# A two-layer graph network: a search on the chip and a table of edges in place of one set of scatters, in reordered stages

**Profile.** The page is one execution under the profiler, slowest core; times in us unless marked ns, Lnnn a source line. Parts: engine busy times, 40 slices in busy tenths (PEclk is TensorE's granted clock), DMA queues, the critical chain, the costliest instruction groups (busy, mean ns, idle before and its releaser), DMA issues. The chain is left out here.

```text
span 1752.5 us, 17375 instructions
## 1 busy us (share of the span) xinstructions
PE 1062.1 (61%) x3323; PEld 505.0 (29%) x3323; DVE 1107.5 (63%) x1742; ACT 724.6 (41%) x1130; POOL 1326.8 (76%) x1007
## 2 busy tenths in 40 slices
PE   0476666666675757666444440688856566566655
PEld 0133223222232322245434340233322222222221
DVE  2879787988887888859676762244443444434342
ACT  0455555556555555535444442233323223232321
POOL 5877787778788787507788887688888888888886
PEclk9877767676776677665555555566677777776775
DMA  2354445454454545322111121122222122222220
GB/s 57 89 136 118 128 116 132 125 134 125 123 135 113 141 107 147 83 81 48 43 37 43 37 52 20 31 49 45 44 49 42 42 48 42 49 42 49 42 49 16
DMA packets 108868, 131.73 MB, mean 75 GB/s; under 512 B 70456, under 2 KB 80671, under 8 KB 108856
## 3 DMA queue, kind: packets, MB, share of 16 engines
q1 hardware_dynamic: 60856, 99.94, 21.4%
q0 software_dynamic: 48000, 31.66, 10.1%
HBM read 67.72 MB, written 64.20 MB: 75 GB/s over the span
## 5 line engine op out<-in xcount | busy, mean ns | idle before, releaser
L477 POOL DMA_INDIRECT xe<-in_x_dram,idx_now x400 | 563.3, 1408 | 163.1 <-issue 126.0
L495 POOL DMA_INDIRECT node_table<-h1e,lidx x200 | 247.1, 1236 | 121.7 <-DVE h1e L1001 61.1
L512 POOL DMA_INDIRECT cat<-node_table,sidx x200 | 270.3, 1352 | 65.6 <-issue 58.4
L522 POOL DMA_INDIRECT out_dram<-res,fidx x200 | 245.2, 1226 | 69.4 <-issue 51.2
L1191 PE MATMUL psum_all<-h1t,wc_bh 64*96 64x500 f32 x200 | 147.3, 826 | 120.7 <-ACT c1t L582 120.7
L1091 DVE TENSOR_TENSOR fill<-fill,g3t 64x500 f32<-64x500 f32 x50 | 33.7, 674 | 290.1 <-ACT g3t L685 290.1
L1191 PE MATMUL psum_all<-h1t,wc_h 64*96 64x500 f32 x200 | 136.9, 771 | 100.5 <-ACT h1t L574 80.0
L1287 PE MATMUL psum_all<-ident,cat 125*96 125x125 f32 x200 | 52.0, 415 | 177.2 <-DMA cat<-node_table,sidx 177.2
L1159 PE MATMUL psum_all<-c1t,wc 96*64 96x500 f32 x400 | 152.5, 817 | 0.0
L582 ACT ACTIVATE c1t<-psum_all,bc 96x500 f32<-96x500 f32 x200 | 125.9, 666 | 55.6 <-PE psum_all L1191 55.2
L559 ACT ACTIVATE n_sq<-h1n 125x1024 f32<-125x1024 f32 x50 | 52.8, 1057 | 225.7 <-DVE h1n L803 225.7
(11 more groups left out here) (149 smaller groups left out, 2295.8 us busy)
## 6 DMA issues: line engine op xcount, KB each, us to landing
xn<-in_x_dram SPq DMA_DIRECT2D x50, 480.0 KB
node_table<-h1n SPq DMA_DIRECT2D x50, 480.0 KB
out_dram<-resn SPq DMA_DIRECT2D x50, 480.0 KB
same<-same_dram SPq DMA_DIRECT2D x50, 250.0 KB, 3.3
xe<-in_x_dram,idx_now POOLq DMA_INDIRECT x400
decay<-decay_dram SPq DMA_DIRECT2D x50, 127.0 KB
node_table<-h1e,lidx POOLq DMA_INDIRECT x200, 2.7
cat<-node_table,sidx POOLq DMA_INDIRECT x200, 3.0
```

Source lines behind the costliest of these rows:

```text
L477: pool.indirect_dma_start(out=xe[s][:, g, :], out_offset=None, in_=x, in_offset=bass.IndirectOffsetOnAxis(ap=idx_now[s][:, g:g + 1], axis= ...
L495: pool.indirect_dma_start(out=node_table, out_offset=bass.IndirectOffsetOnAxis(ap=lidx[slot][:, j:j + 1], axis=0), in_=h1e[slot][:, j, :], ...
L512: pool.indirect_dma_start(out=cat[s][:, j, 0:D], out_offset=None, in_=node_table, in_offset=bass.IndirectOffsetOnAxis(ap=sidx[s][:, j:j + ...
L522: pool.indirect_dma_start(out=out, out_offset=bass.IndirectOffsetOnAxis(ap=fidx[s][:, j:j + 1], axis=0), in_=res[s][:, j, :], in_offset=No ...
```

**Old kernel.**

| what | value |
|---|---|
| median of three runs | 1748.34 us (1745.43 to 1749.8) |
| profiled execution, its time and span | 1754.25 us, 1752.5 us |
| instructions | 17375 |
| PE busy | 1062.1 us (61%) |
| DVE busy | 1107.5 us (63%) |
| ACT busy | 724.6 us (41%) |
| POOL (GpSimd) busy | 1326.8 us (76%) |
| first gathers, line 477, 400 | 563.3 us busy, 163.1 us idle just before them |
| scatters into the table, line 495, 200 | 247.1 us busy, 121.7 us idle |
| gathers from the table, line 512, 200 | 270.3 us busy, 65.6 us idle |
| scatters to the output, line 522, 200 | 245.2 us busy, 69.4 us idle |

**Task.**

```python
h = maximum(layernorm(x), 0)
a = h @ W                                        # attention layer
e = leaky_relu((a @ att_src)[src] + (a @ att_dst)[dst], 0.2)
e = exp(e - segment_max(e, dst)[dst])
alpha = e / (segment_sum(e, dst)[dst] + 1e-16)
x = x + tanh(segment_sum(alpha[:, None] * a[src], dst) + bias)

h = maximum(layernorm(x), 0)                     # message layer
m = gelu(gelu(concat(h[src], h[dst], edge_attr) @ W_m1 + b_m1) @ W_m2 + b_m2)
boxes = segment_sum(m, dst)
c = gelu(gelu(concat(h, boxes) @ W_c1 + b_c1) @ W_c2 + b_c2)
return x + h + c
```

**Change tried.** The node table and the scatters into it are gone. In its place stands a table of 2E rows in edge order: the first E hold x after layer one at each edge's destination (right in the last edge of each destination), the second E hold x + tanh(bias) at each edge's source. A search on the chip finds the row to read for each edge: Sign on ACT compares the sources with the first key of each row of 125 edges, a product on PE turns those signs into the keys of the one row that can hold the source, and DVE compares and counts. An edge whose source is found reads the first half, any other its own row of the second.

The order is new. In the first stage the 400 gathers of x run with the search, with softmax in seven chunks of rows, and with attention of the chunks that are ready; kept rows are stored turned in DRAM. Then come the dense nodes, which no longer store a table, beside the 200 gathers from the table of edges. Then come the messages, which normalise what was gathered and scatter to the output. Products add the node's two halves and the result in PSUM. All hardware loops are unrolled, and bounds checks on gathers are gone.

```diff
+CHUNK_PAIRS = (5, 5, 5, 4, 3, 2, 1)
+ATTEND_AT = {6: (0,), 7: (1,), 8: (2,), 9: (3,), 10: (4,), 11: (5,), 12: (6,), 13: (7,), 14: (8,), 15: (9,),
+             16: (10,), 17: (11,), 18: (12,), 19: (13,), 20: (14, 15), 21: (16,), 22: (17, 18), 23: (19,),
+             24: (20, 21), 25: (22,), 26: (23,), 27: (24,)}
+SEARCH_AT = {0: (0, 1), 1: (2, 3), 2: (4, 5), 3: (6, 7), 4: (8, 9), 5: (10, 11), 6: (12,), 7: (13,), 8: (14,),
+             9: (15,), 10: (16,), 11: (17,), 12: (18,), 13: (19,), 14: (20,), 15: (21,), 16: (22,), 17: (23,),
+             18: (24,)}
+STEPS = 29
...
-    node_table = nc.dram_tensor("node_table", [N, D], fp32).ap()
+    table = nc.dram_tensor("table", [2 * E, D], fp32).ap()
+    kept_dram = nc.dram_tensor("kept_dram", [2 * D, E], fp32).ap()
...
         @block.gpsimd
...
-            trips(pool, p1)
-            pool.wait_ge(p1_done, 1)
...
-                        pool.indirect_dma_start(
-                            out=node_table, out_offset=bass.IndirectOffsetOnAxis(ap=lidx[slot][:, j:j + 1], axis=0),
-                            in_=h1e[slot][:, j, :], in_offset=None,
...
+            for i in range(PAIRS):
+                if i >= 4:
+                    pool.wait_ge(esum_ok, i - 3)
+                for t in range(TP * i, TP * (i + 1)):
+                    pool.indirect_dma_start(
+                        out=keep[:, t, 0, :], out_offset=None, in_=x,
+                        in_offset=bass.IndirectOffsetOnAxis(ap=src_i[:, t:t + 1], axis=0)).then_inc(d_x[i % 4], 16)
...
+            for q in range(PAIRS):
+                p = PAIRS - 1 - q
+                for t in range(TP * p, TP * (p + 1)):
+                    pool.indirect_dma_start(
+                        out=keep[:, t, 0, :], out_offset=None, in_=table,
+                        in_offset=bass.IndirectOffsetOnAxis(ap=table_i[:, t:t + 1], axis=0))\
+                        .then_inc(d_gath[q // 5], 16)
+            for s in range(2):
+                pool.wait_ge(d_res[s], 32 * PAIRS)
+            for v in range(UNITS):
+                u = UNITS - 1 - v
                 pool.wait_ge(res_ok, v + 1)
+                for t in range(TE * u, TE * (u + 1)):
                     pool.indirect_dma_start(
+                        out=out, out_offset=bass.IndirectOffsetOnAxis(ap=first_idx[:, t:t + 1], axis=0),
+                        in_=keep[:, t, 0, :], in_offset=None,
+                        bounds_check=last_node, oob_is_err=False).then_inc(d_fin, 16)
...
         @block.vector
...
+            for k in range(STEPS):
+                js, qs = ATTEND_AT.get(k, ()), SEARCH_AT.get(k, ())
+                c = chunk_at.get(k)
+                edges = k < PAIRS
+                last = js and js[0] >= 1
+                if edges:
+                    sums_edges(k)
+                    centre_edges(k)
+                if c is not None:
+                    softmax_rows(c)
+                if js:
+                    weigh(js[0])
+                if last:
+                    centre_last(js[0] - 1)
+                if edges:
+                    default_rows(k)
+                if js:
+                    running_sums(js[0], 0)
...
+                for q in qs[1:]:
+                    search(q)
+                for j in js[1:]:
+                    weigh(j)
+                    centre_last(j - 1)
+                    running_sums(j, 0)
+                    variance_last(j - 1)
+                    running_sums(j, 1)
+                    finish_last(j - 1)
+                    attend(j)
...
+            for i in range(PAIRS):
+                sums_nodes(i, 0)
+                sums_nodes(i, 1)
+                variance_nodes(i, 0)
+                variance_nodes(i, 1)
+                if i >= 1:
+                    finish_nodes(i - 1, 0)
...
+                normalise(i, 0)
+                normalise(i, 1)
+                add_nodes(i, 0)
...
+            for v in range(UNITS):
+                q, s = v // 2, v % 2
+                more = q + 1 < PAIRS
+                fill_back(v)
+                if more and s == 0:
+                    centre_gathered(q + 1)
+                if more and s == 1:
+                    finish_gathered(q + 1)
+                if v >= 1:
+                    box_sums(v - 1)
+                if v >= 2:
+                    finish_rows(v - 2)
+                if more and s == 0:
+                    variance_gathered(q + 1)
...
         @block.tensor
...
+            for v in range(UNITS):
+                if v >= 2:
+                    turn_back_edges(v - 2)
+                turn_cat(v)
+                if v >= 1:
+                    node_hidden(v - 1)
+                messages_hidden(v)
+                node_rows(v)
+                if v >= 1:
+                    node_out(v - 1)
+                pe.wait_ge(m1_ok, v + 1)
+                if v >= 1:
+                    pe.wait_ge(m2_ok, v)
+                pe.matmul(psum[4][0:D, 0:UE], wm2[:, :], msg_h[:, :], start=True, stop=True).then_inc(m2_ps, 1)
```

More of the change, by code:

```diff
@@ new lines, in gnn_two_layer_kernel @@
+        x1_src = two("x1_src", [P, TP, D])
+        src_b = two("src_b", [RR, PE_])
+        side = sb("side", [RR + 1, RB, PE_])
+        match = sb("match", [P, TP, P])
+        found = sb("found", [P, TP])
+        place = sb("place", [P, TP])
+        pen = sb("pen", [CN, CHUNKS, P])
+        same_c = sb("same_c", [CN, CHUNKS, P])
+        pen_min = sb("pen_min", [CN, CHUNKS])
+        z_row = sb("z_row", [CN, P])
+        e_row = sb("e_row", [CN, P])
+        m_row = sb("m_row", [CN, P])
+        m_run = sb("m_run", [CN, P + 1])
@@ L137, in gnn_two_layer_kernel @@
[L137 to L141, removed]
-        scope[0] = first_phase
[L144 to L151, removed]
+        place_col = sb("place_col", [P, 1])
@@ new lines, in gnn_two_layer_kernel @@
+        att_rep = sb("att_rep", [D, 2, 128])
+        att_col = sb("att_col", [D, 2])
+        w0_t = sb("w0_t", [D, D])
+        setup_phase.close()
+        scope[0] = first_phase
+        wh = sb("wh", [P, TP, D1])
+        decay = two("decay", [D1, PE_])
+        acc = two("acc", [D1, UE])
+        den_eps = sb("den_eps", [P, TP])
+        den_inv = sb("den_inv", [P, TP])
+        den_last = sb("den_last", [P, TP])
+        att_out = sb("att_out", [P, TP, D])
+        kept = two("kept", [P, TP, 2 * D])
@@ L153, in gnn_two_layer_kernel @@
+        x1_dst = two("x1_dst", [P, TP, D])
+        l_cen = sb("l_cen", [P, TP, D])
+        l_sq = sb("l_sq", [P, TP, D])
+        l_var = sb("l_var", [P, TP])
+        l_std = sb("l_std", [P, TP])
+        l_rstd = sb("l_rstd", [P, TP])
+        kept_t = two("kept_t", [2 * D, UE])
+        first_phase.close()
+        scope[0] = ctx
         xn = two("xn", [P, TN, D])
@@ L162, in gnn_two_layer_kernel @@
         resn = two("resn", [P, TN, D])
[L164 to L204, removed]
+        var = sb("var", [P, 2, TN])
+        std = sb("std", [P, 2, TN])
+        rstd = sb("rstd", [P, 2, TN])
+        g_sum = sb("g_sum", [P, TP])
+        g_cen = sb("g_cen", [P, TP, D])
+        g_sq = sb("g_sq", [P, TP, D])
+        g_var = sb("g_var", [P, TP])
+        g_std = sb("g_std", [P, TP])
+        g_rstd = sb("g_rstd", [P, TP])
+        cat = two("cat", [P, TP, D + DE])
         cat_t = sb("cat_t", [D + DE, UE])
         same = two("same", [2 * D, UE])
-        fill = two("fill", [2 * D, UE])
-        pair = two("pair", [2 * D, UE])
+        kept_b = two("kept_b", [2 * D, UE])
+        fill = [sb(f"fill{s}", [2 * D, UE]) for s in range(3)]
         msg_h = sb("msg_h", [HM, UE])
@@ L235, in gnn_two_layer_kernel @@
         esq_ok = sem("esq_ok")
-        evar_ok = sem("evar_ok")
-        std_ok = sem("std_ok")
-        rstd_ok = sem("rstd_ok")
+        x1s_ok = sem("x1s_ok")
         eprod_ok = sem("eprod_ok")
         edot_ok = sem("edot_ok")
+        evar_ok = sem("evar_ok")
+        estd_ok = sem("estd_ok")
+        erstd_ok = sem("erstd_ok")
         esc_ok = sem("esc_ok")
+        hrstd_ok = sem("hrstd_ok")
         keeph_ok = sem("keeph_ok")
         logit_ok = sem("logit_ok")
-        xdst_ok = sem("xdst_ok")
-        d_xn = [sem(f"d_xn{s}") for s in range(2)]
-        nx1_ok = [sem(f"nx1_ok{s}") for s in range(2)]
+        d_x1s = sems("d_x1s")
+        d_src = sems("d_src")
+        side_one = sem("side_one")
+        side_ok = sem("side_ok")
+        key_ps = sem("key_ps")
+        match_ok = sem("match_ok")
+        found_ok = sem("found_ok")
+        place_ok = sem("place_ok")
+        table_ok = sem("table_ok")
+        z_ps = sem("z_ps")
+        ends_ps = sem("ends_ps")
+        before_ps = sem("before_ps")
+        w_ps = sem("w_ps")
+        m_step = sem("m_step")
+        exp_ok = sem("exp_ok")
+        mask_ok = sem("mask_ok")
+        weight_ok = sem("weight_ok")
+        d_decay_out = sem("d_decay_out")
+        wh_ok = sem("wh_ok")
+        whw_ok = sem("whw_ok")
+        wht_ps = sem("wht_ps")
+        d_dec = sems("d_dec")
+        acc_ok = sem("acc_ok")
```

(310 more changed lines are left out.)

1313 lines of the change are left out of this document (604 added, 709 removed).

**Predicted.** The prediction took gathers to bound the first stage, dense chains the second and an engine loop the messages: 765 + 490 + 475 us, with some 5 us of barriers, 1735 us. Range: 8 in 10 between 1650 and 1825 us.

**After the run.** The edit cost 10.9% of the run time.

The changed kernel takes 1938.86 us (median of 4, 1934.23 to 1942.63) against 1748.45 us: 1.109 times the time before, with a 95% interval of 1.1055 to 1.1126. It is slower by 190 us.

What follows compares the result with a forecast made beforehand.

Steps and rivals of the forecast that it cites:

- the loop's length: Message stage: 9.2 us a unit, from 4.8 us to the message product, 3.4 us to the box scan's end, plus row products.
- the three terms: Whole kernel: first stage 765 us, dense stage 490 us and messages 475 us.
- the 5 us of barriers: Whole kernel: some 5 us of barriers added to the stage times in the sum to 1735 us.
- First stage: Gathers with search and attention: 20 us setup, 684 us for 400 gathers, about 60 us exposed tail; 765 us.
- The 0.3 us taken between gathers: First stage: 0.3 us added to each of 400 gathers at 1.41 us, giving 684 us.
- Dense stage: Dense nodes: DVE's seven passes take 8.5 us, PE and ACT chains don't hide fully; 9.8 us, 50 units, 490 us.
- That the stage stands on the path: Dense stage: the dense work gets a stage of its own with only 200 gathers beside it, 490 us.
- Messages: Message stage: 9.2 us a unit over 50 units plus both ends, 475 us.
- The loop's terms: Message stage: node layer's first product to message product 4.8 us, from there to the end of the box scan 3.4 us.
- the some 690: Message stage of the kernel before, with 200 gathers and 200 scatters: read as some 690 us.
- The way to the other side: DVE falls behind, tail 90 us, dense stage 11 us a unit with PE near half clock; kernel about 1825 us.
- a loop through the engines binds instead: Message stage: GpSimd's share falls to four scatters, about 6 us a unit, so an engine loop of 9.2 us binds.

**Why the prediction was wrong.**

The forecast was 1735 us, slightly faster than before; the kernel took 1939, slower by 11%.

**The main cause is PE's clock in the message stage.** The forecast took the loop's length from PE's products and the box scan, DVE's running sum of the messages of each destination, and left out what stands ahead of that scan in DVE's order. In every second unit that is the last step of the next pair's normalisation. It waits for Sqrt on ACT, whose table load takes 1.28 us, so the scan starts 2.5 us late and PE, which waits for the scan, stands idle for 2.9 us. In that gap or within 1.2 us of its end the granted clock falls from 1.0 (2.4 GHz) to 0.5 (1.2 GHz), and it stays there for 14 to 17 us after most of these gaps; in one it stood at half through 15 us of work without a break. The stage takes 640 us at a mean clock of 0.65. With the box scan moved ahead of that step, and nothing else, the kernel took 1727.7 us, with a clock of 1.0 in the message stage: 211 us less, and 1.3% below the kernel before (ratio 0.9874, interval 0.984 to 0.9907), which is a small gain at most. With the order left as it was and useless products put into the gap, it took 1782.4 us. So about 156 us of the loss are the clock and 55 us the wait.

The Trainium skill, "TensorE: Matmul & The Clock Gate", section "What's actually happening", says that the throttled state is the default and activity releases it. The trace agrees in that the clock fell in or just after the gap and stayed at 1.0 through the body of the message stage once the gap was gone or filled; that the throttled state is the default, no run here shows. The Trainium skill, "ScalarE: Activation LUTs", section "What ACT_TABLE_LOAD costs", gives about 1283 ns for a load with a drain of about 1380 ns added to it. The loads in the message stage took 1283 ns on average, and no such drain shows around the load at 1566.60 us: it started 0.02 us after the end of the activation before it, and Sqrt started 0.02 us after the load's end.

Point by point (the errors of the three terms are -22, +68 and +165 us; with the 5 us of barriers, which have no place of their own in the trace, they make the miss of some 205 us):

- First stage, 765 us predicted (20 of setup, 684 of gathers, 60 of tail): it took 743. The gathers were done near 647 us, at 1.27 to 1.30 us each plus 0.3 us between them rather than 1.41, and the tail of softmax and attention was about 95 us rather than 60. Two errors that nearly cancelled: that the stage came out so close was luck. The 0.3 us taken between gathers was low for the rows it came from, which give 109.1 us over 280 gathers, 0.39 us, with the waits.
- Dense stage, 490 us predicted at 9.8 us a unit: 558 us at 11.2. Between 780 and 1280 us DVE waited 67 us for PE's last transposes of a unit and 27 us for ACT's squares; the clock was 0.77 over the stage. That this clock too comes from gaps in PE's work, of up to 1.7 us here, wasn't tried; why a unit takes 11.2 us stays open. That the stage stands on the path was right: without it the changed kernel took 1441.9 us, 497 us less, while the kernel before loses only 99 us (1648.3 us) without the same work. The reordering put the 372 us of attention beneath the first gathers, which lengthened that stage by 15 us, and took the dense work out from there, 558 us: this trade alone costs 15 + 558 - 372 = 201 us, and the messages were to pay for it.
- Messages, 475 us predicted at 9.2 us a unit: 640 us, or 12.8 a unit with both ends. This is the step that failed. The loop's terms, 4.8 us from the node layer's first product to the message product and 3.4 us from there to the end of the box scan, fit a unit in which nothing else stands ahead of the scan: with the scan first they measure 4.74 us and about 3.0 us, and a unit takes 7.8 us. That the first of them fits is in part luck. The row it was read from holds a product at half clock (1.88 us, 1.08 at full clock) and no products that turn the nodes' rows back; the changed loop has 1.1 us of such row products there, and full clock when the scan comes first. What was missed is the new step ahead of the scan in DVE's order and that it waits for a table on ACT. I also took PE's durations from single rows (1.00 us for the message product) without asking which clock they held; at the other level the same product takes 1.88 us, and six groups of products of about this length stand in a row in the loop. Before the change, too, the stage took 652 us, not the some 690 that I had read.
- The way to the other side that I named, 1825 us, put half clock into the dense stage (11 us a unit) and growth into the tail (90 us). Both came nearly so, 11.2 us a unit at a mean clock of 0.77 and 95 us. But with the messages at the forecast 475 us that makes about 1776 us; the other 165 us are the loss in the message stage, which that way didn't name.

That gathers leave the message loop and a loop through the engines binds instead was right, and with the scan first the stage falls from 652 to some 425 us. Over all, though, the best order measured here gains only 20 us, since the dense work is on the path.

**What to carry to other kernels.**

When a stage stops being bound by transfers and PE becomes its bound, look at the longest stretch in which PE waits, not at the sum: a 2.9 us gap cost on average 2.2 us as a wait and 6.2 us as clock, in each of 25 places. In each in-order queue put first what closes the loop, and behind it what a later unit needs, above all when that waits for a table load. And before moving work under a long transfer ask what lies there already: here 372 us went under the gathers and 558 us came out.

**What was not expected of the hardware.**

Adding work made the kernel faster: 150 useless products of 256 columns took 156 us off it. And the granted clock doesn't come back as fast as it goes: it fell within a gap of 2.9 us or up to 1.2 us behind it, and in one place was still at half through 15 us of unbroken work on PE.

The same indirect gather costs GpSimd more beside some passes of DVE. From the table of edges it took 1.46 us on average beside the dense stage, and 1.27 us in the run without that stage. The average is a mix of two kinds, as the changed kernel's timeline shows (start us, us taken):

```profile
850.25 1.22 DVE L1150 TENSOR_REDUCE n_sum<-x1n 125x16 f32<-125x1024 f32 x1
850.47 1.21 POOL L565 DMA_INDIRECT keep<-table,table_i  x1 [0.30 <-issue]
851.58 1.23 DVE L1154 SCALAR_TENSOR_TENSOR h1n<-n_sum,x1n 125x1024 f32<-125x1024 f32 x1
851.98 1.90 POOL L565 DMA_INDIRECT keep<-table,table_i  x1 [0.30 <-issue]
...
856.25 1.21 DVE L1180 TENSOR_TENSOR resn<-psum_all,s1n 125x1024 f32<-125x1024 f32 x1
857.22 1.21 POOL L565 DMA_INDIRECT keep<-table,table_i  x1 [0.30 <-issue]
...
860.83 1.22 DVE L1168 TENSOR_TENSOR s1n<-x1n,h1n 125x1024 f32<-125x1024 f32 x1
861.17 1.96 POOL L565 DMA_INDIRECT keep<-table,table_i  x1 [0.30 <-issue]
```

Of the 200 gathers 68 took more than 1.5 us, and each of these met, within its first 1.2 us, a DVE pass that reads two operands from SBUF, the on-chip memory (lines 1147, 1154, 1168 and 1171); 134 gathers met one. The 66 that met none took 1.21 us each, also beside passes that read one operand (L1150) or one of two from PSUM (L1180). In the first stage of the kernel before it is the same: all 85 gathers above 1.5 us, of 400, met such a pass, and the 99 that met none took 1.27 us on average, also the 61 of them that ran while over 120 GB/s moved. So heavy transfers alone don't slow them. That the passes do is read from what ran together, as no run varied them alone; it would also explain why the first gathers came down from 1.41 to 1.28 us on average when the dense work left that stage.
